# Row statistics for the expert layer: made where the row is finished and gathered from a table

### What is the reference?

```python
def _layernorm(x, axis=-1, eps=1e-05):
    m = jnp.mean(x, axis=axis, keepdims=True)
    v = jnp.var(x, axis=axis, keepdims=True)
    return (x - m) / jnp.sqrt(v + eps)
...
idx = jnp.argmax(einsum('sp,tp->st', pe, sign(tile_sigs)), axis=-1)   # one expert per position
...
x = x + _L0_attn_ref(_layernorm(x), ...)        # Mamba-2
x = x + _L0_xattn_ref(_layernorm(x), ctx_1024, ctx_1024, adj, mask, ...)
x = x + _L0_ffn_ref(_layernorm(x), tile_sigs, W, b)   # y[b, s] = W[idx[s]] @ xn[b, s] + b[idx[s]]
```

### Which lines change?

In batches 0 to 6 the stage `op` makes mean and variance right behind the residual add, from the tile that it has just written, and the last of its four tiles is followed by a store of the batch's 512 pairs to a table `mv_d` in device memory (512 positions x 14 numbers). Each gather of a block's early rows gets a second indirect DMA that fetches the 14 numbers of each position. The statistics of gathered rows remain for the late column alone (batch 7). The four stages of `fs` for a block become one, which only adds epsilon to the variances. The first gather waits in addition for the stores of the table and for the last use of the buffer that the numbers go to.

```diff
-STAGES.update({("fs", k, n): {"dve": 960 + 80 * k + 20 * n} for k in range(STATS_IN) for n in range(B // 2)})
+STAGES.update({("fs", k): {"dve": 1020 + 80 * k} for k in range(STATS_IN)})
...
+        mv_d = nc.dram_tensor("mv_d", (S, 2 * LAST), F32, kind="Internal").ap()
...
+        st3, mv3 = sb("st3", [P, 6]), sb("mv3", [P, C, 2])
...
                         if b < LAST:
                             sp.dma_start(x2_early[q * P:(q + 1) * P, b * E:(b + 1) * E], x1[:, q, :]).then_inc(sems[f"x2_out{q % 2}"], 16)
+                            if q == C - 1:
+                                sp.wait_ge(sems["mean_var3"], at("mean_var3", b, C))
+                                sp.dma_start(mv_d.rearrange("(c p) n -> p c n", p=P)[:, :, 2 * b:2 * b + 2], mv3[:, :, :]).then_inc(sems["mv_out"], 16)
...
                         dve.tensor_tensor(x1[:, q, :], bank(stg, b)[:, 0:E], x1[:, q, :], ALU.add).then_inc(read(stg, b), 1)
+                        if b < LAST:
+                            dve.wait_ge(read(stg, b), read_at(stg, b))
+                            dve.bn_stats(st3[:, :], x1[:, q, :]).then_inc(sems["stats3"], 1)
+                            if q == 0:
+                                dve.wait_ge(sems["mv_out"], at("mv_out", b, 0))
+                            dve.wait_ge(sems["stats3"], at("stats3", b, q + 1))
+                            dve.bn_aggr(mv3[:, q, :], st3[:, :]).then_inc(sems["mean_var3"], 1)
...
                 def stats(g, rows):
-                    done = sum(len(ROWS[i]) for i in range(g))
-                    for o, (k, j) in enumerate(ROWS[g]):
-                        if o in rows:
-                            if g != AHEAD and j == 0:
-                                dve.wait_ge(f_in[k], 16)
-                            if j == B - 1:
-                                dve.wait_ge(f_in_late[k], 16)
-                            dve.bn_stats(st_f[:, k, 6 * j:6 * (j + 1)], x_f[k][:, j * E:(j + 1) * E]).then_inc(step["f_stats"], 1)
-                    for o, (k, j) in enumerate(ROWS[g]):
-                        if o in rows:
+                    if len(ROWS[g]) - 1 in rows:
+                        late = [k for k, j in ROWS[g] if j == B - 1]
+                        done = sum(1 for i in range(g) for _, j in ROWS[i] if j == B - 1)
+                        for k in late:
+                            dve.wait_ge(f_in_late[k], 16)
+                            dve.bn_stats(st_f[:, k, 6 * (B - 1):6 * B], x_f[k][:, LAST * E:ROW]).then_inc(step["f_stats"], 1)
+                        for o, k in enumerate(late):
                             dve.wait_ge(step["f_stats"], done + o + 1)
-                            dve.bn_aggr(mv_f[:, k, 2 * j:2 * j + 2], st_f[:, k, 6 * j:6 * (j + 1)]).then_inc(step["f_mean_var"], 1)
-                    if len(ROWS[g]) - 1 in rows:
-                        dve.wait_ge(step["f_mean_var"], done + len(ROWS[g]))
+                            dve.bn_aggr(mv_f[:, k, 2 * (B - 1):2 * B], st_f[:, k, 6 * (B - 1):6 * B]).then_inc(step["f_mean_var"], 1)
+                        dve.wait_ge(step["f_mean_var"], done + len(late))
+                        if g != AHEAD:
+                            dve.wait_ge(f_in[ROWS[g][0][0]], 16)
+                            dve.wait_ge(f_mv[ROWS[g][0][0]], 16)
...
+                            pool.wait_ge(sems["y_gated"], at("y_gated", b + 1, 0))
+                            pool.wait_ge(sems["mv_out"], at("mv_out", LAST, 0))
...
                 def early(k):
                     pool.indirect_dma_start(x_f[k][:, 0:LAST * E], None, x2_early, bass.IndirectOffsetOnAxis(row_of[:, k:k + 1].bitcast(U32), 0),
                                             bounds_check=S - 1, oob_is_err=False).then_inc(f_in[k], 16)
+                    pool.indirect_dma_start(mv_f[:, k, 0:2 * LAST], None, mv_d, bass.IndirectOffsetOnAxis(row_of[:, k:k + 1].bitcast(U32), 0),
+                                            bounds_check=S - 1, oob_is_err=False).then_inc(f_mv[k], 16)
```

More of the change, by code:

```diff
@@ L365, in build @@
             pv=GROUPS, sums_out=C, sums_turned=C, recip=C, heads_normed=C,
-            x2_out0=16 * 2, x2_out1=16 * 2)
+            x2_out0=16 * 2, x2_out1=16 * 2, stats3=C, mean_var3=C, mv_out=16)
         sems = {n: sem(n) for n in PER}
@@ L400, in build @@
         f_in = [sem(f"f_in{k}") for k in range(BLOCKS)]
+        f_mv = [sem(f"f_mv{k}") for k in range(BLOCKS)]
         f_in_late = [sem(f"f_in_late{k}") for k in range(BLOCKS)]
@@ L1338, in m @@
                     if k == "fs":
-                        stats(stg[1], (2 * stg[2], 2 * stg[2] + 1))
+                        stats(stg[1], range(B))
                     if k == "op":
@@ L1367, in stats @@
                             k, w = ROWS[g][0][0], len(ROWS[g])
-                            dve.tensor_scalar(ve[:, k, 0:w, :], var[:, k, 0:w, :], EPS, None, ALU.add).then_inc(step["f_var_eps"], 1)
+                            dve.tensor_scalar(ve[:, k, 0:w, :], var[:, k, 0:w, :], 0.0, EPS, ALU.max, ALU.add).then_inc(step["f_var_eps"], 1)
                 def normalise(i):
```

### What did one profiled run look like?

One profiled execution on the slowest core, in us unless ns is written; L12 is line 12 of the kernel. 1 busy time (PEld: TensorE's weight loads), 2 busy tenths in 40 slices (PEclk: granted clock), 3 DMA queues, 4 the chain that ended last, 5 costly groups with the idle time before them and its releaser, 6 DMA issues. The chain is left out here.

```text
span 1228.6 us, 29870 instructions
## 1 busy us (share of the span) xinstructions
PE 1125.7 (92%) x10292; PEld 834.4 (68%) x10292; DVE 986.3 (80%) x2518; ACT 811.5 (66%) x1500; POOL 610.0 (50%) x531
## 2 busy tenths in 40 slices
PE   4678999999999999999999999999999999987797
PEld 2346677777777677767767776767777777766554
DVE  5867887888879887888878787988878887868686
ACT  2324786668676777678667876677567867677532
POOL 4554467336833574545742672447442682330376
PEclk9789999999999999999999999999999999999999
DMA  7042105400432023400531033302440042152013
GB/s 213 1 120 78 53 7 145 125 27 27 122 90 92 27 71 97 132 6 28 155 117 31 27 101 100 103 16 68 107 119 29 27 106 70 59 168 90 14 34 138
DMA packets 101812, 96.52 MB, mean 79 GB/s; under 512 B 17342, under 2 KB 76993, under 8 KB 100897
## 3 DMA queue, kind: packets, MB, share of 16 engines
q1 hardware_dynamic: 92912, 76.42, 20.3%
q0 software_dynamic: 6528, 17.57, 6.4%
q10 hardware_dynamic: 2224, 0.62, 0.2%
HBM read 71.49 MB, written 27.26 MB: 80 GB/s over the span
## 5 line engine op out<-in xcount | busy, mean ns | idle before, releaser
L1010 ACT ACTIVATE T<-T,nmx 128x512 f32<-128x512 f32 x512 | 369.3, 724 | 181.2 <-DVE nmx L1414 178.4
L1414 DVE CUSTOM_DVE_ANT_0 T<-ps,am 128x512 f32<-128x512 f32 x512 | 348.7, 685 | 97.9 <-PE ps L559 97.3
L755 PE MATMUL pt<-ident,T 128*128 128x128 f32 x2048 | 311.5, 275 | 13.7 <-ACT PT L972 12.9
L755 PEld LDWEIGHTS pt<-ident,T 128*128 128x128 f32 x2048 | 248.9, 142 | 89.3 <-issue 37.4
L559 PE MATMUL ps<-k_st,q_st 128*128 128x512 f32 x512 | 259.0, 506 | 12.7 <-DMA q_st<-q_d 12.1
L972 ACT COPY PT<-pt 128x512 f32<-128x512 f32 x352 | 201.8, 573 | 10.9 <-PE pt L755 10.8
L1502 POOL TENSOR_TENSOR dmask<-triu,dA 128x1024 fp32r<-128x1024 f32 x64 | 132.5, 2142 | 49.8 <-DVE dA L1212 49.8
L774 PE MATMUL po<-PT,va 128*17 128x128 f32 x4096 | 139.3, 277 | 16.0 <-issue 8.1
L774 PEld LDWEIGHTS po<-PT,va 128*17 128x17 f32 x4096 | 103.7, 98 | 39.8 <-issue 38.4
L559 PEld LDWEIGHTS ps<-k_st,q_st 128*128 128x128 f32 x512 | 97.8, 191 | 43.0 <-issue 22.0
L1477 POOL TENSOR_TENSOR xc<-xc,ygT 128x512 f32<-128x512 f32 x90 | 120.3, 1337 | 7.5
(11 more groups left out here) (230 smaller groups left out, 1954.5 us busy)
## 6 DMA issues: line engine op xcount, KB each, us to landing
k_st<-k_d SPq DMA_DIRECT2D x256, 64.0 KB, 2.2
q_st<-q_d SPq DMA_DIRECT2D x256, 64.0 KB, 2.5
am<-in_mask SPq DMA_DIRECT2D x8, 1024.0 KB, 5.5
k_d<-kp SPq DMA_DIRECT2D x32, 256.0 KB, 2.6
am<-in_adj POOLq DMA_DIRECT2D x8, 1024.0 KB, 10.5
q_d<-qp SPq DMA_DIRECT2D x128, 64.0 KB, 1.6
xio<-in_x SPq DMA_DIRECT2D x8, 512.0 KB, 4.4
xio<-in_ctxT SPq DMA_DIRECT2D x8, 512.0 KB, 4.0
```

What stands on the lines that cost most here:

```text
L755: ins = pe.transpose(pt[u % 2][:, kt * P:(kt + 1) * P], T[:, u % RING, kt * P:(kt + 1) * P], ident[:, :])
L1010: act.activation(T[:, u % RING, :], T[:, u % RING, :], ACT.Exp, bias=nmx[:, u % RING:u % RING + 1], scale=-1.0).then_inc(sems["probs"], 1)
L1414: dve.tensor_tensor_reduce(T[:, u % RING, :], ps[(a * UNITS + u) % S_BANKS][:, :], ams[a % 2][:, qt, :], -1.0, 3e38, ALU.add, ALU.min, nmx ...
```

### How fast was the old version?

| | before |
|---|---|
| median of 3 runs | 1230.88 us (1230.84 to 1231.61) |
| profiled execution | 1230.39 us, span 1228.6 us |
| TensorE matmuls busy | 1125.7 us (92%) |
| VectorE busy | 986.3 us (80%) |
| ScalarE busy | 811.5 us (66%) |
| GpSimd busy | 610.0 us (50%) |
| mean granted TensorE clock | 0.984 |

### What did the forecast say?

TensorE was taken to set the pace in blocks 0 to 6 and VectorE in the last block's attention. The terms -5 - 1.5 + 3 + 0.5 = -3 us led to a forecast of 1227.5 us, range 1222.0 to 1231.5.

### Did it help?

Change in run time: +1.4%.

The changed kernel is slower: 1249.1 us (1247.99 to 1249.84) against 1231.24 us for the kernel before, a ratio of 1.0143 with a 95% interval of 1.0128 to 1.0158. The forecast had been 1227.5 us, in a range of 1222.0 to 1231.5.

What follows compares the result with a forecast made beforehand.

Steps and rivals of the forecast that it cites:

- the rival: Blocks 0 to 6: half of the 19 us reaches TensorE, last block gains only 4 us, 1234.5 us; chance of slower 0.14.
- The gain in the last batch: Last block's attention: taking 13.6 us of early-row statistics off VectorE gains 5 us, with TensorE's 22.30 us as floor.
- The gain in the expert stage: Expert stage, four steps of 11.31 us instead of 9.80: 28 statistics and aggregates gone from VectorE gain 1.5 us.
- the two extra gathers: First expert pairs: small gathers cost GpSimd about 1.3 us each, two fall there, 0.5 us lost at most.
- the price of the statistics in batches 0 to 6: Finished row tiles: 28 pairs bring 19 us to VectorE; a sixth reaches TensorE, 3 us lost.

### Why was the prediction wrong?

The prediction read the limits of the stages rightly. Two terms of its sum failed, and one of them decided the outcome. (The sum, -3 us from 1230.88, gives 1227.9 us where 1227.5 was forecast, and the rival's terms give 1235.4 where 1234.5 was said; neither slip matters here.)

- **The gain in the last batch held.** The prediction gave 5 us for taking 28 statistics out of a stretch where VectorE was busy for 27.70 of 30 us. In the stretch from which they went, the last 15 of that batch's 64 attention units, 7.1 us are gained, with and without statistics in batches 0 to 6. Over the whole last batch 4.7 us are left, since the changed kernel loses 2.4 us in its first units, 1.1 of them by the statistics of two tiles of batch 6. VectorE fell to 17.55 us of 30 there, and TensorE's granted clock rose from 0.89 to 1.00.
- **The gain in the expert stage did not come.** 1.5 us were forecast for four steps of 11.31 us that TensorE's pace would make 9.80 us. They take 11.11 us. TensorE waits for the normalising operations on VectorE in the slow steps as before, and these took longer: three pairs of them took 2.02, 1.11 and 1.29 us before and 2.01, 1.98 and 1.65 us after, where a pair takes 0.72 us at its fastest; the 1.98 us began at 1219.54 us, while GpSimd ended a scatter and added biases. So they took up much of the time that the statistics had left. The stage behind the last unit grew by 1.6 us, also in the kernel without statistics in batches 0 to 6; 0.5 us had been allowed for the two extra gathers there. They stand ahead of the gathers of the last batch's rows, the last of which leaves GpSimd 2.2 us later against the last unit than before; no run separates their share.
- **The step that failed is the price of the statistics in batches 0 to 6.** The prediction took 28 pairs of operations at 0.68 us, 19 us of VectorE work, saw some 25 us of idle VectorE time in 150, and let a sixth through, 3 us. They cost some 24 us: with the statistics of that stage left out, and all stores and gathers kept, the kernel took 1225.2 us, a ratio of 0.9949 to the kernel before, where the change has 1.0143. More than the whole work came through. The rival that the prediction named, half of the work reaching TensorE because score tiles wait for VectorE (1234.5 us), pointed the right way, but was too small and did not have the main cause.
- **The main cause is what the 0.6 us push into GpSimd's way.** Of the four row tiles that a batch finishes (tiles 0 to 3), tile 1 loses most. Behind its residual add stands the 128x1024 product for L, a matrix that TensorE reads next. In the kernel before it began 0.41 us ahead of GpSimd's 128x1024 mask product and took 1.53 us. With the statistics in front it begins 0.34 us behind it and takes 2.64 us; TensorE idles for 1.33 us, and the attention unit behind it comes 1.85 to 1.86 us later in six of seven batches. VectorE's next product of two tiles, yg (128x512), is caught by GpSimd's residual sum and takes 1.42 us instead of 0.78. Two thirds of what batches 0 to 6 lose (12.9 of 19.4 us) stand at this one place. When only GpSimd's mask product was made to wait for L, with the statistics where they were, the loss at this place fell to 6.4 us and the ratio from 1.0143 to 1.0065, 9.6 us.
- **Moving the work alone was no cure.** With tile 1's statistics behind L, L took 1.53 us again, but yg began 0.24 us behind GpSimd's residual sum and took 2.72 us; the ratio stayed at 1.0128. With that sum made to wait as well it was 1.0059. The amount of work was the same in both, so amount alone does not set the loss.
- **The rest is in part the work itself.** With L and yg at their old times, tile 1's 0.6 us of statistics still make the next unit 0.57 us later in each batch, 4.1 us in all, and tile 2's cost as much, 3.5 us in the six batches counted there. Another 1.9 us stayed at tile 1, which no run separated from the wait that was added. At tiles 0 and 3 the same work cost 0.4 and 0.1 us in all: it delays a score tile, and the delay is made up within two units. Why it is not made up at the other two places was not tried. The mean idle share of VectorE, by which the prediction priced all four places alike, does not show the difference.
- **Open:** at the starts of the batches 0.7 to 4.1 us were lost in the runs with statistics and 0.1 us without. TensorE waits there for the queries, and in some batches its clock falls behind that wait (0.51 granted from 506.20 us, after a wait of 2.24 us). The kernel before has such stretches as well, 0.83 from 900 to 910 us, so how much of it the change makes was not settled. The 2.5 us ahead of the first unit vary from -0.2 to 2.9 us over kernels whose work there is alike, and are not laid to the change. No run made both GpSimd products wait with the statistics ahead of L, and none gave the kernel before the same waits, so whether they would shorten it too is not known.

The Trainium skill states, in "SBUF — State Buffer", section "Who interferes with whom", that a VectorE instruction with two SBUF inputs contends with a GpSimd instruction that reads SBUF, and that the second to issue is blocked until the first is done. The trace agrees in both orders: with L first the mask product took 2.88 us instead of 1.89, with the mask product first L took 2.64 us instead of 1.22 to 1.53. Used ahead of the prediction, it would have asked which products stand behind the new work; the rows for it were in the trace.

### What carries over to other kernels?

Before work is put on an engine with idle time, look at the next instructions of that engine at each place: the same 0.6 us cost 0.6 us a batch at two places of this kernel and next to nothing at two others, so an idle share does not price them. Look as well at what GpSimd starts in the same microsecond: VectorE products of two tiles that slipped behind a long GpSimd operation took up to 2.72 us instead of 0.78 here. Ordering one such pair with one semaphore made the kernel 9.6 us faster, 6.5 us of it at that place. A difference of unit starts between two traces finds such places faster than busy shares.

### What did the runs show of the hardware?

VectorE products of two tiles changed their time with the order of their start against GpSimd's: a 128x1024 one took 1.53 us when it began ahead and 2.64 us when it began 0.34 us behind, and a 128x512 one 0.78 us ahead, 1.42 us when it began 1.51 us behind and 2.72 us when it began 0.24 us behind. After TensorE had waited 1.90 us in the run with tile 1's statistics behind L, its granted clock was 0.53 from 605.5 to 608.9 us, the lower of its two levels (1.2 of 2.4 GHz), and four 128x128 turns took 1.06 us there instead of 0.60. The five other waits of 1.88 to 1.90 us at that place in the same trace were followed by no such fall.
